# Two heads of 512 keys in each score slot of the long blocks, and weights loaded as thirds into a ring of four places

### What is the reference?

```python
h = layernorm(x)
q, k, v = split(h @ w_qkv.T + b_qkv, 3)        # 16 heads of 64
q, k = rope(q), rope(k)
s = where(causal, q @ k.T / sqrt(64), -inf)
x = x + (softmax(s) @ v) @ w_out.T + b_out
h = layernorm(x)
real, imag = split(h, 2)                        # 512 each
x = x + concat([real @ Wr.T - imag @ Wi.T + br, real @ Wi.T + imag @ Wr.T + bi])
```

### What was edited?

In the blocks with `tt` >= 8 a pair of beats now serves a pair of heads. The even beat holds keys 0 to 1023 of both heads and the odd beat the rest, and each slot holds 512 keys (or what is left) of both heads, side by side; for `tt` < 12 the odd beat has one slot. The two heads of a slot lie in different halves of the 128 partitions of Q and K. The minimum of a slot is one instruction for both heads, the exponential one for each head. All exponentials of an even beat wait for the joint minimum of its two slots, those of an odd beat for that of all slots; in the program they stand half a beat later than before. The factor is now taken once for each pair of beats and head.

The weights of a step come in three parts (Q, K, V) of 256 columns, into a ring of four places, each with its own semaphore. A part is loaded when the part four before it has been read for the last time. The planner's rules on when the first Q, K and V fills of a step may come are rewritten to this. The DMA descriptor area of GpSimd shrinks from 8192 to 4096 bytes. The diff, cut to its core:

```diff
 def _slot_parts(beat, i):
     b, g, tt, h0, nh = beat
     nk = 128 * (tt + 1)
     if nh == 4:
         return [(2 * i, 0, nk, 0), (2 * i + 1, 0, nk, SPW)]
     if nh == 2:
         return [(h0 + i, 0, nk, 0)]
-    return [(h0, 0, 1024, 0)] if i == 0 else [(h0, 1024, nk - 1024, 0)]
+    k0 = 1024 * (h0 % 2) + SPW * i
+    w = min(SPW, nk - k0)
+    first = h0 - h0 % 2
+    return [(first + n, k0, w, SPW * n) for n in range(2)] if w > 0 else []
+def _place(beat, i):
+    return sum(p[2] for p in _slot_parts(beat, 0)) if i else 0
+def _columns(beat):
+    return sum(p[2] for i in range(2) for p in _slot_parts(beat, i))
...
                 u = 8 * s + 2 * sp + (m == "K")
                 for eo in range(2):
                     before = [(("F", u - 1, 1), 2.0)] if eo == 0 and u > 0 else []
-                    if u > 0 and sp == 0 and m == "Q":
-                        before = [(("F", u - 1, 1), 5.5), (("V", s - 1, 3, 1), 5.5)]
+                    if s > 0 and sp == 0 and m == "K" and eo == 0:
+                        before.append((("F", u - 3, 1), 6.0))
                     if eo == 1:
                         before = [(("F", u, 0), 0)]
                     job(("F", u, eo), nq, dq - (3.5 if m == "Q" else 0), 1.75, *x, *before)
             for h in range(2):
-                before = [(("F", 8 * s, 1), 0)] if s > 0 and sp == 0 else []
+                before = [(("F", 8 * s - 1, 1), 6.0)] if s > 0 and sp == 0 else []
                 job(("V", s, sp, h), nv, dv, 1.75, *x, *before)
         big = 10 ** 6
...
                         pool.append((at + 0.7, ("ROPE", key[1])))
                     else:
                         pool.append((p + 1.0, ("ROPE", key[1])))
-                if key[0] == "V" and key[2] == 3 and key[3] == 1 and key[1] + 1 < 4 * self.NB:
-                    pool.append((max(p, self.pos["F", 8 * key[1] + 7, 1]) + 1.5,
-                                 ("W", key[1] + 1)))
+                n = None
+                if key[0] == "F" and key[2] == 1 and key[1] % 8 >= 6:
+                    n = 3 * (key[1] // 8) + key[1] % 2 + NWR
+                if key[0] == "V" and key[2:] == (3, 1):
+                    n = 3 * key[1] + 2 + NWR
+                if n is not None and n < 12 * self.NB:
+                    pool.append((p + 1.2, ("W", n)))
                 if key[0] == "PV" and key[1] == self.last[self.beats[key[1]][:3]]:
                     sp.append((p + 1.4, ("ON", key[1])))
         for c in range(8):
             pool.append((46 + 3 * c, ("WO", c)))
         pool.append((45, ("FFLD", 0)))
+        pool.append((9, ("W", NWR - 1)))
         for i in range(8):
             pool.append((50 + 9 * i, ("UN", i)))
...
     fills, num, nth = P.fills, P.num, P.nth
     NSTEP = 4 * NB
     nc = bass.Bass("TRN2", target_bir_lowering=False,
-                   dynamic_dma_scratch_size=8192)
+                   dynamic_dma_scratch_size=4096)
     d_x = nc.dram_tensor("x", [NB, T, D], F32, kind="ExternalInput").ap()
     d_w = nc.dram_tensor("wg", [4, D, 768], F32, kind="ExternalInput").ap()
...
         qS = sb("qS", [128, 4 * 2 * SPW], BF16)
         kS = sb("kS", [128, KR * 2 * SPW], BF16)
         vS = sb("vS", [128, KR * 16 * 65], BF16)
-        wS = sb("wS", [128, 8 * 768], BF16)
+        wS = sb("wS", [128, NWR * 8 * 256], BF16)
         pS = [sb(f"pS{i}", [128, T], BF16) for i in range(NP)]
         ptS = [sb(f"ptS{i}", [128, T], BF16) for i in range(NPT)]
         onS = [sb(f"onS{i}", [128, 256], BF16) for i in range(NO)]
...
-            return max([num["F", 8 * s + 2 * sp + 1, 1], num["V", s, sp, 1]])
+        def weights(s, m):
+            n = 3 * s + m
+            return s_w[n % NWR], 64 * (n // NWR + 1)
+        def last_fill(n):
+            s, m = n // 3, n % 3
+            if m == 2:
+                return max(num["V", s, sp, h] for sp in range(4) for h in range(2))
+            return max(num["F", 8 * s + 2 * sp + m, 1] for sp in range(4))
...
                 if P.PREV[sl] >= 0:
                     e.wait_ge(s_exp, EXP[P.PREV[sl]])
                 parts = _slot_parts(beats[k], i)
-                diag = nh > 1 or i == 1
+                diag = parts[0][1] + parts[0][2] == 128 * (tt + 1)
                 for h, k0, w, col in parts:
                     r0 = 64 * (h % 2)
                     o = slot(sl) + col
             def project(j, bank, u, eo):
                 s, sp, m = u // 8, u // 2 % 4, u % 2
                 if eo == 0:
-                    if m == 0 and sp == 0:
-                        e.wait_ge(s_w, 128 * (s + 1))
+                    if sp == 0:
+                        e.wait_ge(*weights(s, m))
                     e.wait_ge(s_xt, nth["XT", s // 4, 4 * sp + 3])
-                c0 = 256 * m + 128 * eo
                 for c in range(8):
-                    mm = e.matmul(bank[0:128, 0:SPW], w3[:, c, c0:c0 + 128],
+                    mm = e.matmul(bank[0:128, 0:SPW], w3[:, (3 * s + m) % NWR, c, 128 * eo:128 * eo + 128],
                                   xT3[:, c, SPW * sp:SPW * sp + SPW],
                                   start=(c == 0), stop=(c == 7))
                 mm.then_inc(s_fill, 1)
             def project_v(j, bank, s, sp, half):
-                e.wait_ge(s_w, 128 * (s + 1))
+                if sp == 0:
+                    e.wait_ge(*weights(s, 2))
                 e.wait_ge(s_xt, nth["XT", s // 4, 4 * sp + 3])
                 for t in range(2):
                     tt = 4 * sp + 2 * half + t
                     for c in range(8):
                         mm = e.matmul(bank[0:128, 256 * t:256 * t + 256],
                                       xT3[:, c, 128 * tt:128 * tt + 128],
-                                      w3[:, c, 512:768],
+                                      w3[:, (3 * s + 2) % NWR, c, :],
                                       start=(c == 0), stop=(c == 7))
                 mm.then_inc(s_fill, 1)
...
             def values(j, bank, q):
                 b, g, tt, h0, nh = beats[q]
                 s = 4 * b + g
-                heads = [(q, h0 + i, (tt + 1) * i) for i in range(nh)]
-                if nh == 1:
-                    heads = [(q - 1, h0 - 1, 0), (q, h0, 0)]
+                two = nh == 1
                 e.wait_ge(s_ve, nth["V", s, tt // 4, 1])
-                for kq in sorted({kq for kq, _, _ in heads}):
+                for kq in (q - 1, q) if two else (q,):
                     e.wait_ge(s_pt[kq % NPT], 16 * (kq // NPT + 1))
-                for n, (kq, h, c0) in enumerate(heads):
+                for n in range(2 if two else nh):
+                    h = h0 - 1 + n if two else h0 + n
                     for c in range(tt + 1):
-                        two = nh == 1
                         o = 65 * (2 * n + c // 8 if two else n)
+                        kq, at = q, 128 * ((tt + 1) * n + c)
+                        if two:
+                            kq = q - 1 + c // 8
+                            i = c // 4 % 2
+                            w = _slot_parts(beats[kq], i)[n][2]
+                            at = _place(beats[kq], i) + w * n + 128 * (c % 4)
                         mm = e.matmul(bank[0:128, o:o + 65],
-                                      ptS[kq % NPT].ap()[:, 128 * (c0 + c):128 * (c0 + c) + 128],
+                                      ptS[kq % NPT].ap()[:, at:at + 128],
                                       v4[:, (4 * s + c // 4) % KR, c % 4, h, :],
                                       start=(c % 8 == 0 if two else c == 0),
                                       stop=(c == tt or two and c == 7))
...
             def minimum(k, i):
                 b, g, tt, h0, nh = beats[k]
                 sl = 2 * k + i
-                m = mn.ap()[:, 8 * (k % 4):8 * (k % 4) + 8]
-                e.wait_ge(s_s, sl + 1)
+                m = minima(k)
                 parts = _slot_parts(beats[k], i)
+                e.wait_ge(s_s, NSL[sl])
+                w = parts[0][2]
                 if len(parts) == 2:
-                    w = parts[0][2]
                     src = sc[0:128, slot(sl):slot(sl) + 1024].rearrange(
                         "p (h f) -> p h f", h=2)[:, :, 0:w]
-                    e.tensor_reduce(m[:, 2 * i:2 * i + 2], src, AX.X, ALU.min
-                                    ).then_inc(s_min, 1)
+                    o = 2 * i if nh == 4 else 6 * (h0 % 2) + 2 * i
+                    e.tensor_reduce(m[:, o:o + 2], src, AX.X, ALU.min).then_inc(s_min, 1)
                 else:
-                    w = parts[0][2]
                     e.tensor_reduce(m[:, i:i + 1], sc[0:128, slot(sl):slot(sl) + w],
                                     AX.X, ALU.min).then_inc(s_min, 1)
-                if nh == 1 and i == 1:
-                    e.wait_ge(s_min, sl + 1)
-                    e.tensor_reduce(m[:, 2:3], m[:, 0:2], AX.X, ALU.min).then_inc(s_m, 1)
+                if nh == 1 and parts[0][1] + w == min(128 * (tt + 1), 1024 * (h0 % 2 + 1)):
+                    o = 4 * (h0 % 2)
```

(91 more changed lines are left out.)

### What does the profiler show before the change?

The page is one execution under the profiler, slowest core; times in us unless marked ns, Lnnn a source line. Parts: engine busy times, 40 slices in busy tenths (PEclk is TensorE's granted clock), DMA queues, the critical chain, the costliest instruction groups (busy, mean ns, idle before and its releaser), DMA issues.

```text
span 1703.5 us, 32919 instructions; the slowest of 8 cores (1683.7 to 1703.5 us)
## 1 busy us (share of the span) xinstructions
PE 1299.4 (76%) x9753; PEld 625.0 (37%) x9872; DVE 1106.6 (65%) x2210; ACT 997.1 (59%) x1581; POOL 660.6 (39%) x713
## 2 busy tenths in 40 slices
PE   3587787488857786775888688886888688888886
PEld 2343343234423443332343333443344344333332
DVE  4567785488548754554876576666877575567873
ACT  4885674466546765454665465665766465455652
POOL 1034366766756353043132314343554355200000
PEclk9687898698867678887999899997998778988999
DMA  8278899988787679754776966788889886766762
GB/s 236 57 141 137 148 154 142 155 140 150 134 134 171 137 138 123 138 112 102 156 137 138 164 130 139 128 161 140 142 151 152 129 149 120 143 134 132 159 151 76
DMA packets 637067, 237.74 MB, mean 140 GB/s; under 512 B 610656, under 2 KB 618848, under 8 KB 636896
## 3 DMA queue, kind: packets, MB, share of 16 engines
q1 hardware_dynamic: 608496, 161.62, 56.2%
q0 software_dynamic: 28400, 74.02, 19.5%
HBM read 65.69 MB, written 16.78 MB: 48 GB/s over the span
## 4 chain that ended last, share of the span: by engine, by line
PE 38%; DMA 14%; DVE 14%; issue 13%; POOL 9%; ACT 8%; SPq 3%; DVEq 0%; ACTq 0%; POOLq 0%; another core or an unknown queue 0%
PE gb L676 9%; PE sc L656 7%; DVE mnS L819 6%; DMA ptS<-pS 6%; PE gb L744 5%; PE gb L730 5%; PE gb L718 4%; DMA wS<-wg 4%; ACT pS L984 4%; PE gb L687 3%; DMA xr<-x 2%; DVE lnS L880 2%; SPq L618 2%; PE sc L664 1%; POOL stg L1118 1%
## 5 line engine op out<-in xcount | busy, mean ns | idle before, releaser
L984 ACT ACTIVATE pS<-sc,mnS 128x1024 bf16<-128x1024 f32 (+7 forms) x768 | 649.4, 866 | 477.3 <-DVE mnS L819 183.6
L819 DVE TENSOR_REDUCE mnS<-sc 128x1 f32<-128x1024 f32 (+7 forms) x640 | 628.2, 993 | 218.6 <-PE sc L664 114.8
L656 PE MATMUL sc<-kS,qS 64*128 64x512 bf16 (+3 forms) x1280 | 370.4, 377 | 82.2 <-ACT pS L984 80.5
L676 PE MATMUL gb<-xT,wS 128*128 128x512 bf16 x957 | 277.1, 439 | 103.1 <-DMA wS<-wg 60.6
L1111 POOL TENSOR_TENSOR eoT<-eoF,s 128x512 f32<-128x512 f32 x60 | 69.4, 1157 | 447.6 <-ACT eoF L1009 446.4
L718 PE MATMUL gb<-vS,ptS 128*128 128x65 bf16 x4352 | 186.7, 201 | 61.5 <-DMA ptS<-pS 35.0
L718 PEld LDWEIGHTS gb<-vS,ptS 128*128 128x128 bf16 x4352 | 162.9, 102 | 134.7 <-issue 134.5
L676 PEld LDWEIGHTS gb<-xT,wS 128*128 128x128 bf16 x1024 | 105.8, 110 | 231.2 <-issue 164.8
L656 PEld LDWEIGHTS sc<-kS,qS 64*128 64x128 bf16 x1280 | 79.2, 95 | 252.7 <-issue 226.8
L744 PE MATMUL gb<-wtS,x2T 128*128 128x512 bf16 x488 | 128.9, 408 | 36.4 <-ACT x2T L1042 32.9
L1200 POOL DMA_DIRECT2D y<-xr x32 | 17.7, 552 | 348.4 <-DVE xr L906 348.4
(11 more groups left out here) (77 smaller groups left out, 1443.0 us busy)
## 6 DMA issues: line engine op xcount, KB each, us to landing
xr<-x POOLq DMA_DIRECT2D x48, 512.0 KB, 5.4
y<-xr POOLq DMA_DIRECT2D x32, 512.0 KB, 3.3
wS<-wg POOLq DMA_DIRECT2D x64, 192.0 KB, 10.5
qS<-stg POOLq DMA_DIRECT2D x64, 128.0 KB, 3.1
kS<-stg POOLq DMA_DIRECT2D x60, 128.0 KB, 3.2
xr<-x SPq DMA_DIRECT2D x11, 512.0 KB, 7.1
ptS<-pS SPq DMA_TRANSPOSE x352, 4.3
ptS<-x SPq DMA_DIRECT2D x5, 512.0 KB, 13.4
```

The costliest lines, as they stand in the source:

```text
L656: mm = e.matmul(sc[0:128, o + c0:o + c0 + cw], q3[r0:r0 + 64, tt // 4, h // 2, 128 * (tt % 4):128 * (tt % 4) + 128], k3[r0:r0 + 64, (4 * s ...
L676: mm = e.matmul(bank[0:128, 0:SPW], w3[:, c, c0:c0 + 128], xT3[:, c, SPW * sp:SPW * sp + SPW], start=(c == 0), stop=(c == 7))
L819: e.tensor_reduce(m[:, i:i + 1], sc[0:128, slot(sl):slot(sl) + w], AX.X, ALU.min).then_inc(s_min, 1)
L984: e.activation(out=pS[k % NP].ap()[:, at:at + w], in_=sc[0:128, slot(sl) + col:slot(sl) + col + w], func=AF.Exp, scale=-1.0, bias=m[:, mc: ...
```

### What were the times without the change?

| | before |
|---|---|
| time, median of 3 runs | 1696.96 us (1694.0 to 1707.04) |
| profiled execution: own time; span of its slowest core | 1705.04 us; 1703.5 us |
| spans of the 8 cores | 1683.7 to 1703.5 us |
| TensorE busy (PE) | 1299.4 us, 76% |
| VectorE busy (DVE) | 1106.6 us, 65% |
| ScalarE busy (ACT) | 997.1 us, 59% |
| GpSimd busy (POOL) | 660.6 us, 39% |
| mean granted TensorE clock, slowest core | 0.861 |
| DMA queue of the transposes and other hardware transfers | 56.2% of 16 engines |
| DMA queue issued by GpSimd (weights, x, results) | 19.5% of 16 engines |
| chain that ended last | PE 38%, DMA 14%, DVE 14%, issue 13%, POOL 9%, ACT 8% |

### What happened to the run time?

Change in run time: +1.3%.

The changed kernel took 1723.6 us where the kernel before took 1701.8 us in the same comparison: a ratio of 1.013, with a 95% interval of 1.007 to 1.019. It is slower by 1.3%.

The account below looks back on a forecast made before the run. The prediction took the long blocks to be held mostly by TensorE's program order. It summed 1697 - 40 (weights) - 40 (paired scores) + 20 (exponentials) = 1637, and predicted 1640 us, range 1580 to 1710.

Parts of the forecast that it names:

- 40 less for the weights: TensorE's five waits for weights, 60.6 us: a ring loads the next step's first third early, counted as 40 us saved.
- 40 less for the paired scores: Score matmuls on different partition halves run together; about 80 us of TensorE saved, half counted, 40 us.
- 20 more for ScalarE's split exponentials: Two exponentials of 512 replace one of 1024 in 384 slots: 100 us more on ACT, 20 us on the path.
- this wait: Exponentials in long blocks start only after the joint minimum, which keeps PSUM banks longer; no separate size given.
- the strongest way to the other side: Later, longer exponentials keep score banks full, TensorE waits; nearly 100 us on the path, about 1755 us; slower chance 0.12.
- The 0.55 us that the prediction read as two of 512 columns: Score matmuls before the change: two of 512 columns of one head were taken to need 0.55 us.
- the 80 us that were counted: Score matmuls: some 400 pairs of 512 columns each save up to 0.2 us, about 80 us of TensorE.

### Why was the prediction wrong?

The forecast was 1640 us: 1697 us before, 40 less for the weights, 40 less for the paired scores, 20 more for ScalarE's split exponentials. The changed kernel took 1723.6 us.

**What decided.** All exponentials of a beat wait for the joint minimum of its two slots, and there are places for only three slots in PSUM. That wait is the main cause of the slowdown: with each slot's exponentials under the slot's own minimum and nothing else moved (so without the work that would bring the sums to one scale), the changed kernel took 1653 us in place of 1724 us, 70 us less and 2.9% under the kernel before. In the trace of the changed kernel the engines stand in a ring: ScalarE for the joint minimum, TensorE for ScalarE to empty a slot (221 us in all, 80.5 us before), VectorE for the new scores. Before the change the first slot's exponential needed only that slot's minimum, so one slot could drain while the other was being filled. Part of the 70 us may come by way of the clock (0.856 and 0.853 on the two dies with the wait, 0.871 and 0.867 without it); that was not separated.

The parts of the change, put in one after the other, show the size of each:

| kernel | time | ratio to before (95% interval) |
|---|---|---|
| the ring of weights alone | 1673.7 us | 0.983 (0.974 to 0.992) |
| and paired scores, one exponential for both heads of a slot, under the slot's own minimum | 1665.7 us | 0.978 (0.969 to 0.986) |
| and one exponential for each head | 1685.5 us | 0.990 (0.987 to 0.994) |
| and the exponentials half a beat later in the program | 1653.1 us | 0.971 (0.964 to 0.977) |
| and all exponentials of a beat under its joint minimum: the change | 1723.6 us | 1.013 (1.007 to 1.019) |

The second row also lacks the wait that each head's second slot had for a joint minimum before. Its 8 us are not clear of the noise; the steps behind it are.

**The step that failed.** The prediction saw this wait. It said that exponentials start only after the joint minimum and that this keeps banks longer. But it gave the wait no price: the only bad term was work, 100 us more for ScalarE, of which 20 us were put on the path because "ACT has room between". Free time on an engine says nothing of a wait within a ring of buffers. That ring could have been worked out from the trace of before: two minima of 1.22 us each must end before the first of the two slots may be emptied, and between one joint minimum and the next stand the exponentials of both heads (2 x 0.69 us), new scores (0.55 to 0.60 us), a minimum (1.22 us) and the joint one (0.15 us), an estimate of some 3.3 us, while places for three slots hold only half of the next beat. In the trace of the changed kernel 3.7 us lie between two joint minima of the last long block of its first step, and 4.0 us on average in that step's last three blocks (47.8 us for twelve); with each slot's exponentials under its own minimum it is 3.4 us there (40.3 us for twelve). The minimum's duration is in this group of the trace of before:

```profile
L819 DVE TENSOR_REDUCE mnS<-sc 128x1 f32<-128x1024 f32 x320 | 390.0, 1223 | 119.3 <-PE sc L656 100.7 <-PE sc L664 16.2 <-issue 1.6
```

The prediction also named as the strongest way to the other side that TensorE would stand behind full score banks, which is what happened, but laid it to longer exponentials (1755 us) and gave all slower outcomes a chance of 0.12.

**ScalarE's extra work was overpriced.** The prediction counted 2 x 688 ns against 1115 ns for each of 384 slots, 100 us. The number of exponentials did rise by 384 (768 to 1152), but they are busy for 690.5 us in all, against 649.4 before: 41 us. Two exponentials of 512 that follow each other take 1.27 us together, not 1.38, and four take 2.42 us, for they overlap. The Trainium skill says so too, "ScalarE: Activation LUTs", section "What ACT_TABLE_LOAD costs": "Back-to-back ACTIVATEs overlap by ≈ 93 ns". The traces here show about 110 ns (2 x 0.69 - 1.27), and that is the figure to take here. Taking one exponential for both heads, the splitting undone, gave 15 us back under the joint minimum and 20 us without it, so the term of 20 us on the path was nearly right, by luck, from a wrong sum.

**The weights: right way, too much.** The prediction counted 40 us for the ring; alone it brought 28 us (1674 us, ratio 0.983). TensorE's waits for weights fell from 60.6 to 6.6 us, so about half of what was removed came back as time. With the paired scores in, the ring took some 26 us off (about 1750 to 1723.6 us), although the wait for weights without it was only 21.0 us there; the wait's length was no price for it.

**The paired scores: right in work, not in time.** Two score matmuls on different halves of the partitions do run together: at a granted clock of 1.00 a pair of 512 columns takes 0.39 us, where two of one head take 0.60. The 0.55 us that the prediction read as two of 512 columns is a slot of 512 and 384. The lines of before (the slot of 0.55 us by its shapes, and a slot of two times 512), then one of after:

```profile
L656 PE MATMUL sc<-kS,qS x2: 323/354/386, 566.1 to 566.3; 64*128 64x512 bf16 x1, 64*128 64x384 bf16 x1
...
563.71 0.60 PE L656 MATMUL sc<-kS,qS 64*128 64x512 bf16 x2
```

```profile
242.05 0.39 PE L704 MATMUL sc<-kS,qS 64*128 64x512 bf16 x2 [1.03 <-ACT pS L1043]
```

The busy time of all score matmuls fell from 370 to 273 us, somewhat more than the 80 us that were counted. The prediction put half of it, 40 us, on the path. In the change as it is, nothing of it arrived: on top of the ring the slots made the kernel 3.0% slower. With one exponential for both heads, under the slot's own minimum and in its old place, the pairing took the kernel from 1673.7 to 1665.7 us, 8 us, and the intervals of the two ratios overlap: a gain of 40 us from the paired scores was not seen. The 1653.1 us of the paired kernel without the joint minimum owes 32 us to the later place of the exponentials. The Trainium skill has a warning in "TensorEngine Tiling (Array Packing)", section "PSUM Bottleneck": tiling makes TensorE faster, but not the emptying of PSUM. This case's traces agree, in that the score matmuls' busy time fell by 97 us and their wait for exponentials rose by 141; but the larger cost here was the joint condition (70 us), not the speed of emptying.

**What stays open.** Own minima were tried for their time only, so the 1653 us are no kernel that could be used. A kernel that keeps them must weigh each slot's part of the sum by its own factor, which costs more work behind the values; that was not built. The later place of the exponentials was tried with own minima only, not under the joint minimum and not with the ring alone. Why only half of the removed weight waits came back was read from the waits (ScalarE's for GpSimd's rotation rose from 27.3 to 52.6 us with the ring alone) and not tested.

### What carries over to other kernels?

When a change joins two buffers under one condition (both must be full before either may be emptied), price the ring and not the work: add up the durations from one release to the next and set them against the number of places, even if every engine in it has a quarter of its time free. A cheaper producer gains nothing while it waits for places. And take the cost of splitting an instruction from the pair's length in a timeline, not from twice the mean of one.

### What was not expected of the hardware?

Only that the later place of the exponentials in ScalarE's program would pay. With each slot's exponentials under its own minimum, moving them half a beat later took the kernel from 1685.5 to 1653.1 us; ScalarE's wait for minima fell from 296 to 189 us, while TensorE's wait for a score bank rose from 134 to 173 us. ScalarE seems to lose more by coming to a wait early, with other ready work behind it in its program, than the banks lose by being emptied later; that reading is from the waits, and was not tested further.
